# The head of a Mamba and FFN block on Trainium2: weight work ahead of the turned x, loads spread over two queues

## The chip, the cores and the metric

One Trainium2 chip, 8 NeuronCores. Each core runs the same program on 2 of the 16 sequences of x (512 tokens), with all weights repeated. The metric is the device time of the slowest core in microseconds, as the median of several runs.

## What is computed

All values are fp32. x is (16, 256, 128). Cut to what matters:

```python
xn = layernorm(x)                                    # no scale, no shift
xz = xn @ in_proj_w.T                                # 128 -> 512: x_in and z, 256 channels each
x_in = silu(causal_conv4(x_in, conv_w) + conv_b)     # 4 taps over time, per channel
dbc = x_in @ x_proj_w.T                              # delta_in (256), B (16), C (16)
delta = softplus(delta_in @ dt_proj_w.T + dt_proj_b)
h = exp(delta * A) * h + delta * B * x_in            # scan over 256 steps, 16 states a channel
y = sum_s(h * C) + D * x_in
mamba = (y * silu(z)) @ out_proj_w.T
ffn = fp4_linear(silu(fp4_linear(xn, w_gate)) * fp4_linear(xn, w_up), w_down)
out = x + mamba + ffn
```

fp4_linear rounds both operands to FP4 values with one scale for each block of 16 along the contracted dimension.

## The kernel before

The 512 tokens of a core stand as 4 tiles of 128 for the layernorm and the FFN, and as two rows of 256 steps along the free dimension for the Mamba part; the 256 inner channels are two halves of 128 partitions. The order of work is written out by hand, engine by engine, with one semaphore for each kind of event; there is no scheduler. The change lies in the head, which runs until the first scans.

**Loads.** SP (lines 264 to 278) issues x, the delta part of x_proj (xp_nat), in_proj (in_nat), the conv taps (conv_col, 4 KB in runs of 16 bytes), five loads of the FFN weights, then the B and C part of x_proj, three rows of biases and D, w_out and A. Behind a wait for GpSimd's memset it stores the zeroed c_diag (1 MB) to DRAM (line 280). ScalarE issues dt_proj alone (line 316). Three semaphores are shared: conv_in counts in_proj and conv_col, delta_in counts xp_nat and dt_proj, small_in counts five small loads.

**TensorE** (from line 758): two warm-up matmuls on the identity (WARM_UP, lines 759 to 761); the turn of dt_proj (764); the turn of three blocks of in_proj (766); the turn of the normalised x, tile by tile (773 to 776); three of the four products of x_proj with dt_proj, which fuse two projections into deltaT (778); the x product of the second channel half (785); the turn of the four scaled tap matrices (787); the fourth delta product (788); the small turns (789 to 796); and the convolution of the first half as four accumulated matmuls on shifted xnT (798). A "turn" is a transpose through the identity; fp32 matmuls show as two records each.

**ScalarE** copies what TensorE turned out of PSUM (347, 349, 355, 364, 368, 370), scales in_proj's first block by each conv tap (356), makes A (360, 362), loads activation tables (366, 380, 384), applies the silu to the second half (376) and then to the first (379), and the softplus (383).

**VectorE** does the layernorm, the block scales of x and of the FFN weights (224, 221, 222, 223; the weights' behind ffn_in, line 501), and the convolution of the second half as four steps (509, 514) with the small scale steps of x between them. **GpSimd** multiplies by those scales (225).

Behind the head: B and C are stored to DRAM and loaded back broadcast over partitions, GpSimd makes dbx (687), ScalarE the exponentials (330), VectorE the scans (554), TensorE the sum over states.

## Time and profile before

| what | us |
|---|---|
| median of 3 runs | 94.48 (94.43 to 94.72) |
| the profiled execution | 94.14 |
| its span, slowest core (core 6) | 92.3 |
| spans of the 8 cores | 90.0 to 92.3 |
| busy: TensorE, VectorE, ScalarE, GpSimd | 71.9, 73.3, 59.9, 57.5 |

The profile is of one execution. The page shows the slowest core, and the other cores can be asked for. A row of the timeline has the start, the duration, the engine and the source line, the operation with what it writes and reads, and in brackets the idle time before it and what ended that. PE is TensorE's matmuls, PEld its weight loads, DVE VectorE, ACT ScalarE, POOL GpSimd; a q behind a name is the engine's queue issuing. A merged row (x4) spans several instructions.

### The profile page before, as it was taken

Reading aid. Unit: us, or ns where it says so; the run is one execution under the profiler, and the core shown is the slowest. Engines: PE = TensorE matmul, PEld = TensorE weight load, DVE = VectorE, ACT = ScalarE, POOL = GpSimd, SP = SyncE. Lnnn points to the kernel's source line nnn. Section 1 sums busy time; section 2 is a strip of 40 time slices with the busy share of each in tenths; the row PEclk is TensorE's granted clock in tenths of the full one; section 3 lists DMA queues with packets and bytes.
Section 4 is the critical chain, followed back from the end, with each engine's and each line's share of the span. In section 5 each row is a group of like instructions: output and inputs, shape, how many; then the busy total and the mean of one; then the engine's idle time right before and its main releaser. Section 6 shows DMA issues by size and latency. Waiting matters only on the chain.

```text
span 92.3 us, 1503 instructions; the slowest of 8 cores (90.0 to 92.3 us)
## 1 busy us (share of the span) xinstructions
PE 71.9 (78%) x569; PEld 49.1 (53%) x569; DVE 73.3 (79%) x98; ACT 59.9 (65%) x105; POOL 57.5 (62%) x36
## 2 busy tenths in 40 slices
PE   3952999999599998987297089697595897998370
PEld 2220975532234534665285077586493896985260
DVE  0078274997978780499999999999999989999960
ACT  5012552979914999998755757687978999772000
POOL 6600017309799894992970879999589999930000
PEclk9999999999999999999759755799999999999999
DMA  1979910000018799868970000049000000000004
GB/s 36 274 183 248 408 75 0 0 0 0 0 28 232 236 176 344 209 181 277 312 300 32 0 7 0 0 105 346 11 0 0 0 0 0 7 0 0 0 0 114
DMA packets 6258, 9.56 MB, mean 104 GB/s; under 512 B 1510, under 2 KB 4556, under 8 KB 6124
## 3 DMA queue, kind: packets, MB, share of 16 engines
q1 hardware_dynamic: 5980, 9.22, 33.0%
q10 hardware_dynamic: 272, 0.26, 0.9%
q8 instruction: 4, 0.07, 0.3%
q14 instruction: 2, 0.02, 0.1%
HBM read 8.07 MB, written 1.41 MB: 103 GB/s over the span
## 4 chain that ended last, share of the span: by engine, by line
POOL 32%; DMA 17%; PE 14%; issue 13%; DVE 9%; ACT 5%; SPq 5%; POOLq 3%; DVEq 0%
POOL dbx L687 27%; DMA b_rows<-bc_rows_dram 8%; DMA conv_col<-in_L_attn_conv_w 8%; PE misc_ps L754 5%; DVE dbx L570 4%; DVE hs L554 4%; PE dA_ps L770 3%; POOL fp_quotients L235 3%; POOL fp_quotients L225 3%; POOLq L63 3%; PE misc_ps L877 2%; SPq L295 2%; DMA bc_rows_dram<-bc_rows 2%; PE y_ps L748 1%; ACT L380 1%
## 5 line engine op out<-in xcount | busy, mean ns | idle before, releaser
L687 POOL TENSOR_TENSOR dbx<-u,b_rows 128x1024 f32<-128x1024 f32 x14 | 34.9, 2522 | 3.9 <-DMA b_rows<-bc_rows_dram 3.3
L554 DVE TENSOR_TENSOR_SCAN hs<-dA_ps,dbx 128x512 f32<-128x512 f32 x32 | 37.0, 1203 | 0.5 <-ACT dA_ps L330 0.3
L717 PE MATMUL turn_ps<-ident,hs 128*128 128x128 f32 x112 | 18.5, 316 | 9.5 <-DVE hs L554 9.1
L330 ACT ACTIVATE dA_ps<-dt,A_col 128x510 f32<-128x510 f32 x32 | 21.7, 693 | 4.7 <-DVE hs L554 4.6
L717 PEld LDWEIGHTS turn_ps<-ident,hs 128*128 128x128 f32 x112 | 15.6, 200 | 12.4 <-DVE hs L554 10.5
L337 ACT COPY hT<-turn_ps 128x512 f32<-128x512 f32 x28 | 15.3, 588 | 3.5 <-PE turn_ps L717 3.4
L742 PE MATMUL y_ps<-hT,c_diag 128*32 128x128 f32 x224 | 8.9, 311 | 0.0
L225 POOL TENSOR_TENSOR fp_quotients<-fp_values,ffn_scale 128x1120 f32<-128x1120 f32 x1 | 2.1, 2096 | 9.8 <-DVE ffn_scale L223 9.8
L742 PEld LDWEIGHTS y_ps<-hT,c_diag 128*32 128x32 f32 x224 | 7.0, 148 | 1.4 <-issue 0.5
L760 PE MATMUL misc_ps<-ident 128*128 128x512 f32 x4 | 3.8, 1101 | 1.5 <-POOL ident L648 1.5
L463 DVE BATCH_NORM_STATS2 stats<-x_sb 128x6 f32<-128x128 f32 x4 | 0.9, 281 | 4.9 <-DMA x_sb<-in_L_attn_x 4.9
L225 POOL TENSOR_TENSOR fp_quotients<-fp_values,qh_scale 128x1408 f32<-128x1408 f32 x1 | 2.6, 2588 | 3.2 <-DVE qh_scale L223 3.2
L561 DVE TENSOR_TENSOR fp_values<-fp_values,misc_ps 128x352 f32<-128x352 f32 x3 | 1.6, 521 | 3.8 <-PE misc_ps L754 3.6
L570 DVE TENSOR_TENSOR dbx<-hs,b_rows 128x512 f32<-128x512 f32 x4 | 4.1, 1056 | 0.0
L754 PE MATMUL misc_ps<-xnT,inT 128*128 128x512 f32 x6 | 3.7, 704 | 0.0
L229 POOL TENSOR_TENSOR qx<-qx,qx_step 128x512 f32<-128x512 f32 x1 | 2.3, 2277 | 2.3 <-DVE qx_step L228 2.3
L754 PE MATMUL misc_ps<-xnT,convT 128*128 128x512 f32 x8 | 3.6, 592 | 0.0
L235 POOL TENSOR_TENSOR fp_quotients<-fp_quotients,qh_scale 128x1408 f32<-128x1408 f32 x1 | 2.6, 2593 | 1.6 <-DVE fp_quotients L233 1.6
L770 PE MATMUL dA_ps<-dtwT,xp_nat 128*128 128x256 f32 x8 | 3.4, 571 | 0.0
L872 PE MATMUL misc_ps<-downT,hqT 128*128 128x128 f32 (+1 forms) x24 | 3.0, 274 | 0.0
L342 ACT ACTIVATE rstd<-meanvar 128x4 f32<-128x4 f32 x1 | 0.2, 206 | 4.2 <-DVE meanvar L466 4.2
L224 DVE TENSOR_REDUCE ffn_scale<-fp_values 128x70 f32<-128x1120 f32 x1 | 1.3, 1319 | 2.0 <-DMA fp_values<-in_L_ffn_w_down 2.0
(148 smaller groups left out, 130.8 us busy)
## 6 DMA issues: line engine op xcount, KB each, us to landing
b_rows<-bc_rows_dram SPq DMA_DIRECT2D x10, 512.0 KB, 6.8
c_diag_dram<-c_diag SPq DMA_DIRECT2D x1, 1024.0 KB, 6.4
c_diag<-c_diag_dram SPq DMA_DIRECT2D x2, 512.0 KB, 10.0
...
```

The costliest lines, as they stand in the source:

```text
L225: by_rcp = lambda eng, sc, src, q: eng.tensor_tensor(blk(q), blk(src), wide(sc, 2), ALU.mult)
L235: by_scale = lambda eng, sc, q: eng.tensor_tensor(blk(q), blk(q), wide(sc, 1), ALU.mult)
L330: act.activation(cols(dA_ps[j % 2][:, :]), cols(dt[:, half, :]), ACT.Exp, scale=A_col[:, half, s:s + 1]).then_inc(exp_done, 1)
L337: act.copy(hT[:, n % 2, 4 * q:4 * q + 4, :].rearrange("p o d -> p (o d)"), turn_ps[q % 2][:, :]).then_inc(hT_moved, 1)
L554: dve.tensor_tensor_scan(out=hs[n % 3][:, TOK * j:TOK * j + TOK], data0=dA_ps[j % 2][:, :], data1=dbx[n % 3][:, j, :], initial=0.0, op0=AL ...
L570: dve.tensor_tensor(prod[:, j, :], hs[(STEPS - 1) % 3][:, TOK * j:TOK * j + TOK], c_rows[:, j, :], ALU.mult).then_inc(multiplied, 1)
L687: pool.tensor_tensor(dbx[n % 3][:, 2 * p:2 * p + 2, :], u[:, half, :].unsqueeze(1).broadcast_to([P, 2, TOK]), b_rows[:, SG * sg + 2 * p:SG ...
L717: last = pe.transpose(turn_ps[q % 2][:, o * P:o * P + P], cols[:, 4 * q + o, :], ident[:, :])
L742: last = pe.matmul(y, lhsT=by_off(c_diag[:, sg, :])[:, off, :], rhs=hT[:, n % 2, off, :], start=False, stop=(n in (NSG - 1, STEPS - 2) and ...
L754: last = pe.matmul(ps, lhsT=l, rhs=r, start=(k == 0), stop=(k == len(lhs) - 1))
L760: pe.matmul(misc_ps[0][:, :], lhsT=ident[:, :], rhs=ident[:, :].unsqueeze(1).broadcast_to([P, TILES, P]), start=True, stop=True)
L770: return pe.matmul(dA_ps[0][:, DI * kb:DI * kb + DI], lhsT=xp_nat[:, c, kb * P:kb * P + P], rhs=dtwT[:, c, :], start=(c == 0), stop=(c == 1))
```

## The change

WARM_UP goes from 2 to 3. in_proj, conv_col, the B and C part of x_proj, the three rows of biases and D, and A are issued by ScalarE behind dt_proj; w_out moves up to third on SP. conv_in and delta_in are split into in_in, taps_in, xp_in and dtw_in. TensorE does the dt_proj turn, the in_proj turn, all four delta products and the small turns, and then the turn of x, the turn of the taps, the x product and the convolution. ScalarE scales all four taps, copies xnT, copies the turned taps, and only then makes A. VectorE waits for taps_in ahead of the second half's convolution.

```diff
--- before.py
+++ after.py
@@ -44,7 +44,7 @@
 EXP_BITS = (128 + 1) << 23
 STEP_BITS = (22 << 23) + (1 << 22)
 SHRINK = 1.0 - 2.0 ** -22
-WARM_UP = 2
+WARM_UP = 3
 WQ = 6 * P + HID
 
 
@@ -140,8 +140,10 @@
 
 
         x_loaded = sem("x_loaded")
-        conv_in = sem("conv_in")
-        delta_in = sem("delta_in")
+        in_in = sem("in_in")
+        taps_in = sem("taps_in")
+        xp_in = sem("xp_in")
+        dtw_in = sem("dtw_in")
         small_in = sem("small_in")
         a_in = sem("a_in")
         ffn_in = sem("ffn_in")
@@ -262,20 +264,14 @@
         @block.sync
         def _(sp):
             sp.dma_start(x_sb[:, :, :], x_t).then_inc(x_loaded, 16)
-            sp.dma_start(xp_nat[:, :, :], x_proj_w[0:DI, :].rearrange("(c p) k -> p c k", p=P)).then_inc(delta_in, 16)
-            sp.dma_start(in_nat[:, :, :], in_proj_w.rearrange("(c p) k -> p c k", p=P)).then_inc(conv_in, 16)
-            sp.dma_start(conv_col[:, :, :], conv_w.rearrange("(c p) o k -> p c (o k)", p=P)).then_inc(conv_in, 16)
+            sp.dma_start(xp_nat[:, :, :], x_proj_w[0:DI, :].rearrange("(c p) k -> p c k", p=P)).then_inc(xp_in, 16)
+            sp.dma_start(wo_nat[:, :], out_proj_w).then_inc(small_in, 16)
             for m, w in enumerate((w_gate, w_up)):
                 col = 3 * m * P
                 sp.dma_start(ffn_nat[:, col:col + 2 * P].rearrange("p (c k) -> p c k", c=2),
                              w[0:2 * P, :].rearrange("(c p) k -> p c k", p=P)).then_inc(ffn_in, 16)
                 sp.dma_start(ffn_nat[0:HID - 2 * P, col + 2 * P:col + 3 * P], w[2 * P:HID, :]).then_inc(ffn_in, 16)
             sp.dma_start(ffn_nat[:, 6 * P:WQ], w_down).then_inc(ffn_in, 16)
-            sp.dma_start(xp_bc_nat[:, :], x_proj_w[DI:DI + 2 * STATES, :]).then_inc(small_in, 16)
-            for i, src in enumerate((conv_b, dt_proj_b, D)):
-                sp.dma_start(cols_nat[HALVES * i:HALVES * i + HALVES, :], src.rearrange("(c p) -> c p", p=P)).then_inc(small_in, 16)
-            sp.dma_start(wo_nat[:, :], out_proj_w).then_inc(small_in, 16)
-            sp.dma_start(A_col[:, :, :], A_log.rearrange("(c p) s -> p c s", p=P)).then_inc(a_in, 16)
             sp.wait_ge(c_sb_zeroed, 1)
             sp.dma_start(c_dram, c_diag[:, :, :]).then_inc(c_zeroed, 16)
 
@@ -313,7 +309,13 @@
         @block.scalar
         def _(act):
             act.preload_act_table_set("natural_log_exp_and_others")
-            act.dma_start(dtw_nat[:, :, :], dt_proj_w.rearrange("(c p) k -> p c k", p=P)).then_inc(delta_in, 16)
+            act.dma_start(dtw_nat[:, :, :], dt_proj_w.rearrange("(c p) k -> p c k", p=P)).then_inc(dtw_in, 16)
+            act.dma_start(in_nat[:, :, :], in_proj_w.rearrange("(c p) k -> p c k", p=P)).then_inc(in_in, 16)
+            act.dma_start(conv_col[:, :, :], conv_w.rearrange("(c p) o k -> p c (o k)", p=P)).then_inc(taps_in, 16)
+            act.dma_start(xp_bc_nat[:, :], x_proj_w[DI:DI + 2 * STATES, :]).then_inc(small_in, 16)
+            for i, src in enumerate((conv_b, dt_proj_b, D)):
+                act.dma_start(cols_nat[HALVES * i:HALVES * i + HALVES, :], src.rearrange("(c p) -> c p", p=P)).then_inc(small_in, 16)
+            act.dma_start(A_col[:, :, :], A_log.rearrange("(c p) s -> p c s", p=P)).then_inc(a_in, 16)
 
 
             def expo(n, j):
@@ -347,21 +349,21 @@
             act.copy(dtwT[:, :, :].rearrange("p c e -> p (c e)"), turn_ps[1][:, :]).then_inc(moved_dtw, 1)
             act.wait_ge(turned_in, 1)
             act.copy(inT[:, :], y_ps[1][:, 0:3 * P]).then_inc(moved_in, 1)
-            act.wait_ge(conv_in, 32)
+            act.wait_ge(in_in, 16)
+            act.wait_ge(taps_in, 16)
             for k in range(TAPS):
-                if k == 2:
-                    act.wait_ge(made["xnT"], 1)
-                    act.wait_ge(pad_zeroed, 1)
-                    act.copy(xnT[:, :, PAD:PAD + SEQ], seqs(turn_ps[0][:, :])).then_inc(moved["xnT"], 1)
                 last = act.activation(tap_nat[:, k, :], in_nat[:, 0, :], ACT.Copy, scale=conv_col[:, 0, k:k + 1])
             last.then_inc(taps_scaled, 1)
+            act.wait_ge(made["xnT"], 1)
+            act.wait_ge(pad_zeroed, 1)
+            act.copy(xnT[:, :, PAD:PAD + SEQ], seqs(turn_ps[0][:, :])).then_inc(moved["xnT"], 1)
+            act.wait_ge(turned_taps, 1)
+            act.copy(convT[:, :, :].rearrange("p k e -> p (k e)"), y_ps[0][:, :]).then_inc(moved_taps, 1)
 
             act.wait_ge(a_in, 16)
             act.activation(A_col[:, :, :], A_col[:, :, :], ACT.Exp).then_inc(a_exp, 1)
             act.wait_ge(a_exp, 1)
             act.activation(A_col[:, :, :], A_col[:, :, :], ACT.Copy, scale=-1.0).then_inc(a_ready, 1)
-            act.wait_ge(turned_taps, 1)
-            act.copy(convT[:, :, :].rearrange("p k e -> p (k e)"), y_ps[0][:, :]).then_inc(moved_taps, 1)
 
             act.preload_act_table_set("silu_and_others")
             act.wait_ge(turned_small, 1)
@@ -504,6 +506,7 @@
 
 
             dve.wait_ge(made["x"], 1)
+            dve.wait_ge(taps_in, 16)
             tap = lambda k: conv_col[:, 1, k:k + 1]
             x1 = seqs(misc_ps[1][:, :])
             dve.tensor_scalar(conv_x[:, :, :], x1, tap(TAPS - 1), None, ALU.mult).then_inc(conv_step, 1)
@@ -760,32 +763,19 @@
                 pe.matmul(misc_ps[0][:, :], lhsT=ident[:, :], rhs=ident[:, :].unsqueeze(1).broadcast_to([P, TILES, P]),
                           start=True, stop=True)
 
-            pe.wait_ge(delta_in, 32)
+            pe.wait_ge(dtw_in, 16)
             turn(turn_ps[1], [dtw_nat[:, e, c * P:c * P + P] for c in range(2) for e in range(2)]).then_inc(turned_dtw, 1)
-            pe.wait_ge(conv_in, 32)
+            pe.wait_ge(in_in, 16)
             turn(y_ps[1], [in_nat[:, c, :] for c in (1, 2, 3)]).then_inc(turned_in, 1)
 
-            def delta_weights(kb, c):
-
-                return pe.matmul(dA_ps[0][:, DI * kb:DI * kb + DI], lhsT=xp_nat[:, c, kb * P:kb * P + P], rhs=dtwT[:, c, :],
-                                 start=(c == 0), stop=(c == 1))
-
-            for t in range(TILES):
-                pe.wait_ge(ln_step, 13 + t)
-                last = pe.transpose(turn_ps[0][:, t * P:t * P + P], xn[:, t, :], ident[:, :])
-            last.then_inc(made["xnT"], 1)
+
+            pe.wait_ge(xp_in, 16)
             pe.wait_ge(moved_dtw, 1)
-            for kb, c in ((0, 0), (0, 1), (1, 0)):
-                delta_weights(kb, c)
-
-
-            plain = xnT[:, :, PAD:PAD + SEQ]
-            pe.wait_ge(moved["xnT"], 1)
-            pe.wait_ge(moved_in, 1)
-            product(misc_ps[1][:, :], [inT[:, 0:P]], [plain]).then_inc(made["x"], 1)
-            pe.wait_ge(taps_scaled, 1)
-            turn(y_ps[0], [tap_nat[:, k, :] for k in range(TAPS)]).then_inc(turned_taps, 1)
-            delta_weights(1, 1).then_inc(turned_delta, 1)
+            for kb in range(HALVES):
+                for c in range(2):
+                    last = pe.matmul(dA_ps[0][:, DI * kb:DI * kb + DI], lhsT=xp_nat[:, c, kb * P:kb * P + P], rhs=dtwT[:, c, :],
+                                     start=(c == 0), stop=(c == 1))
+            last.then_inc(turned_delta, 1)
             pe.wait_ge(small_in, 16 * 5)
             for c in range(2):
                 pe.transpose(dA_ps[1][:, 32 * c:32 * c + 32], xp_bc_nat[:, c * P:c * P + P], ident[0:32, 0:32])
@@ -794,6 +784,19 @@
                 at = 4 * STATES + 3 * HALVES + d * P
                 last = pe.transpose(dA_ps[1][:, at:at + P], wo_nat[:, d * P:d * P + P], ident[:, :])
             last.then_inc(turned_small, 1)
+
+            for t in range(TILES):
+                pe.wait_ge(ln_step, 13 + t)
+                last = pe.transpose(turn_ps[0][:, t * P:t * P + P], xn[:, t, :], ident[:, :])
+            last.then_inc(made["xnT"], 1)
+            pe.wait_ge(taps_scaled, 1)
+            turn(y_ps[0], [tap_nat[:, k, :] for k in range(TAPS)]).then_inc(turned_taps, 1)
+
+
+            plain = xnT[:, :, PAD:PAD + SEQ]
+            pe.wait_ge(moved["xnT"], 1)
+            pe.wait_ge(moved_in, 1)
+            product(misc_ps[1][:, :], [inT[:, 0:P]], [plain]).then_inc(made["x"], 1)
             pe.wait_ge(moved_taps, 1)
             product(misc_ps[0][:, :], [convT[:, k, :] for k in range(TAPS)],
                     [xnT[:, :, k:k + SEQ] for k in range(TAPS)]).then_inc(made["x"], 1)
```

## Rows read from the trace of the kernel before

**Rows 1.** The page: traffic in its 40 slices; chain by line

```profile
GB/s 36 274 183 248 408 75 0 0 0 0 0 28 232 236 176 344 209 181 277 312 300 32 0 7 0 0 105 346 11 0 0 0 0 0 7 0 0 0 0 114
...
POOL dbx L687 27%; DMA b_rows<-bc_rows_dram 8%; DMA conv_col<-in_L_attn_conv_w 8%; PE misc_ps L754 5%; DVE dbx L570 4%; DVE hs L554 4%; PE dA_ps L770 3%; POOL fp_quotients L235 3%; POOL fp_quotients L225 3%; POOLq L63 3%; PE misc_ps L877 2%; SPq L295 2%; DMA bc_rows_dram<-bc_rows 2%; PE y_ps L748 1%; ACT L380 1%
```

**Rows 2.** Core 6, the chain in order of time: start, us, what

```profile
2.28 7.04 DMA conv_col<-in_L_attn_conv_w
...
20.01 0.69 ACT x_in L379
```

**Rows 3.** The list of cores: span and mean granted TensorE clock

```profile
core 0: 92.2 us, clock 0.939
...
core 2: 90.0 us, clock 0.943
...
core 6: 92.3 us, clock 0.945
```

**Rows 4.** Core 2, timeline, 7 to 18 us

```profile
7.37 0.55 PE L748 MATMUL y_ps<-ident,in_nat 128*128 128x128 f32 x3 [0.50 <-DMA conv_col<-in_L_attn_conv_w]
...
12.04 0.20 DVE L223 TENSOR_SCALAR ffn_scale<-ffn_scale 128x70 f32<-128x70 f32 x1
...
12.26 3.60 PE L754 MATMUL misc_ps<-xnT,convT 128*128 128x512 f32 x8
12.32 2.10 POOL L225 TENSOR_TENSOR fp_quotients<-fp_values,ffn_scale 128x1120 f32<-128x1120 f32 x1 [8.53 <-DVE ffn_scale L223]
...
12.81 1.65 DVE L221 TENSOR_SCALAR qx_scale<-qx_scale 128x32 f32<-128x32 f32 x1
...
17.38 0.67 ACT L379 ACTIVATE x_in<-misc_ps,small_T 128x512 f32<-128x512 f32 x1
```

**Rows 5.** Core 0, timeline, VectorE and ScalarE

```profile
12.39 0.20 DVE L223 TENSOR_SCALAR ffn_scale<-ffn_scale 128x70 f32<-128x70 f32 x1
...
18.64 0.69 ACT L379 ACTIVATE x_in<-misc_ps,small_T 128x512 f32<-128x512 f32 x1 [0.50 <-PE misc_ps L754]
```

**Rows 6.** Core 6, timeline of TensorE: start, us, engine, line [idle before]

```profile
1.53 3.78 PE L760 MATMUL misc_ps<-ident 128*128 128x512 f32 x4 [1.53 <-POOL ident L648]
6.42 1.12 PE L748 MATMUL turn_ps<-ident,dtw_nat 128*128 128x128 f32 x4 [1.10 <-DMA xp_nat<-in_L_attn_x_proj_w]
9.36 0.90 PE L748 MATMUL y_ps<-ident,in_nat 128*128 128x128 f32 x3 [1.83 <-DMA conv_col<-in_L_attn_conv_w]
...
16.37 3.60 PE L754 MATMUL misc_ps<-xnT,convT 128*128 128x512 f32 x8
```

**Rows 7.** Core 7, timeline, TensorE's two marks

```profile
9.28 0.90 PE L748 MATMUL y_ps<-ident,in_nat 128*128 128x128 f32 x3 [1.17 <-DMA conv_col<-in_L_attn_conv_w]
...
15.13 3.60 PE L754 MATMUL misc_ps<-xnT,convT 128*128 128x512 f32 x8
```

**Rows 8.** Core 7, stretches: PE, PEld, DVE, ACT, POOL busy, PEclk, DMA share, GB/s

```profile
6.20:9.30 3.10, 0.68 (x5) 0.44 (x5) 2.07 (x13) 0.88 (x3) 0.00 (x0) 0.90 0.84 214
9.30:11.00 1.70, 1.70 (x8) 1.70 (x9) 1.67 (x6) 0.78 (x3) 0.00 (x0) 0.50 0.92 309
```

**Rows 9.** Core 6, timeline of VectorE, 11 to 19 us

```profile
11.05 1.32 DVE L224 TENSOR_REDUCE ffn_scale<-fp_values 128x70 f32<-128x1120 f32 x1 [1.96 <-DMA fp_values<-in_L_ffn_w_down]
...
13.26 0.20 DVE L223 TENSOR_SCALAR ffn_scale<-ffn_scale 128x70 f32<-128x70 f32 x1
15.05 0.75 DVE L509 TENSOR_SCALAR conv_x<-misc_ps,conv_col 128x512 f32<-128x512 f32 x1 [1.59 <-PE misc_ps L754]
15.72 0.17 DVE L221 TENSOR_SCALAR qx_scale<-qx_scale 128x32 f32<-128x32 f32 x1
...
17.45 0.74 DVE L514 SCALAR_TENSOR_TENSOR conv_x<-misc_ps,conv_col,conv_x 128x506 f32<-128x506 f32 x1
```

**Rows 10.** Core 6, timeline of ScalarE and its queue, 0 to 7 us

```profile
0.77 0.48 ACTq L316 DMA_DIRECT2D dtw_nat<-in_L_attn_dt_proj_w  x1
6.19 0.21 ACT L342 ACTIVATE rstd<-meanvar 128x4 f32<-128x4 f32 x1 [4.17 <-DVE meanvar L466]
```

## The prediction

> **What bounds the kernel now.** I read the page's chain first [rows 1]: its largest parts are GpSimd's dbx products and the transfers that feed them, which this change does not touch; but 8% of the span is a wait for conv_col, a transfer of 4 KB. The chain in order of time puts that wait at 2.28 to 9.32 us, and the first half's silu, fed by the convolution on TensorE, at 20.01 [rows 2]. So the change works on the head, up to this silu; I call its start S. Does time won in the head reach the end? The list of cores answers [rows 3]: core 6 has S at 20.01 and a span of 92.3, 72.3 us behind S; core 2 has S at 17.38 [rows 4] and 90.0, 72.6 behind; core 0 has 18.64 [rows 5] and 92.2, 73.6 behind. Behind S nearly everything shifts one for one; core 0 has 1 us more there in this execution. The sum is therefore over S, core by core, and the slowest core counts.
>
> What sets S in core 6? TensorE's rows [rows 6]: the turn of in_proj sits behind conv_in, a semaphore for in_proj and conv_col together, and starts at 9.36. From there to the start of the four-tap convolution (16.37) is a stretch of 7.0 us of TensorE work without a wait of weight, and the convolution takes 3.60, to 19.97. Core 2 got its conv_col at 7.37 and did the same stretch in 4.9 us, to 12.26 [rows 4]; core 7 in 5.85, from 9.28 to 15.13 [rows 7]. The instructions are the same; the clock is not. Core 7's granted clock was 0.50, the 1.2 GHz level, from 9.3 to 11.0 us, after TensorE had been busy for only 0.68 of the 3.1 us before [rows 8]. Core 6 has the in_proj turn at 0.90 us against 0.55 in core 2.
>
> Core 2 also shows what comes next when TensorE is early. Its convolution was over at 15.86, yet S is 17.38. VectorE had finished the scales of the FFN weights at 12.24 (call it F), and only then turned to the second half's convolution, behind which ScalarE's silus stand. Meanwhile GpSimd began its 2.10 us product at 12.32, and a VectorE scale over 32 elements took 1.65 us, to 14.46, where its like in core 6 takes 0.17 [rows 4, 9]. So S there is F + 5.14. F comes from w_down's landing: in core 6 the scan for the largest values waited 1.96 us for it and F is 13.46 [rows 9].
>
> The Trainium skill (SBUF — State Buffer, "SBUF: two separate sides") has the pair of ports that VectorE and GpSimd share as an exclusive lock, held for an instruction; the 1.65 us row agrees, as it ends with GpSimd's.
>
> **The change, part by part.** *Third warm-up matmul.* Two take 3.78 us, to 5.31 [rows 6], so a third costs 1.9 at this rate, 0.9 at twice the rate: TensorE is free at 6.2 to 7.2 us. The dt_proj turn, now waiting only for its own semaphore, had started at 6.42, so it may be up to 0.8 later. This is hidden: ScalarE's copy behind it is needed only after the in_proj turn at 9. Its use is to shorten the idle time ahead of that turn.
>
> *Separate semaphores.* The in_proj turn no longer waits for conv_col. The trace gives no landing of in_proj alone. Bounds: if one lagging DMA engine carried both, the gain is about 0.1; if in_proj landed as early as core 2's pair, 2.0 (9.36 less 7.37). 4 KB right behind it in the same queue speak for the near end; I take 0.1. ScalarE's tap scaling does wait for conv_col, but taps are turned last now, about 4 us behind the in_proj turn, so a conv_col 2 us later is still covered; VectorE's new wait for it is covered in the same way.
>
> *Queues.* Seven loads leave SP's queue for ScalarE's and w_out goes up to third in SP's. ScalarE's issue takes 0.48, eight make 4 us, over by about 4.8, and its first waiting instruction starts at 6.19 [rows 10]: hidden. The c_diag store is now issued 3 us sooner, behind w_down in the same queue, and nobody waits for it before B and C have been stored: nothing, or a little contention. w_out and, from the other queue, the 32 KB for B and C and the 16 KB of A now move ahead of or beside w_down: 176 KB. At the page's 183 to 248 GB/s in the second and third full slices [rows 1] that is 0.7 to 1.0 us; a second queue can fill the dip in that row, so the lower bound is 0. I take 0.5 for F.
>
> *Order on TensorE.* All four delta products and the five small turns go ahead of the turned x, and the x product comes right ahead of the convolution. The instructions in the stretch are the same, so its length changes by the clock alone. xn was wanted right behind the in_proj turn, near 10 us, and is wanted near 12 now: a late x no longer counts. The small turns now stand ahead of x and need five loads; unmoved they were never waited for, and here they are issued 3 to 5 us sooner: nothing, but if one were late everything behind would be. What does cost: the x product used to end 1.3 us ahead of the convolution (15.05 against 16.37), now together with its start. From the product's end VectorE's half takes 3.14 (15.05 to 18.19) [rows 9] and its silu, of the size of that at S, 0.7 [rows 2], so with the gaps S comes 3.9 behind it, while TensorE's half would allow 3.65: plus 0.25.
>
> *Order on ScalarE.* The tap copy passes ahead of the two small operations on A, which now stand in front of the table load: 0.5 us, beside the 3.60 of the convolution. At nothing; if that cover were gone, 0.5.
>
> *Clock.* Bounds for the stretch: 4.9 (core 2, fast throughout) and 7.0 (core 6). With the third warm-up a core is busy into 6.2 to 7.2 but then idle again until 9.3. I take core 7's 5.85, one slow piece: idle time before the turn remains and is like core 7's.
>
> **Sum.** Core 6: 9.36 - 0.1 + 5.85 + 3.9 = 19.0 by TensorE; 13.46 + 0.5 + 5.14 = 19.1 by VectorE. S falls from 20.01 to 19.1, by 0.9. Core 0: F was 12.59 [rows 5]; 12.59 + 0.5 + 5.14 = 18.2 against 18.64, by 0.4, and its span becomes 91.8. So core 6 hands the role of slowest to a core that was never as late, and of 0.9 us only 0.4 to 0.5 is seen. I take 0.4: the execution 94.14 (span 92.3, so 1.8 lies around it) becomes 93.7, and since it stood 0.3 below the median of 94.48, the median becomes 94.1. About 0.3% (0.28 us) is what a measurement here can tell.
>
> **Rivals.** *More is won*: the clock stays at 2.4 GHz through the stretch and w_down is no later. Then F alone decides: core 0 17.7, down 0.9, so 93.5. Core 2 is for it, the idle time before 9.3 against. 0.15.
>
> *Nothing seen*: w_down lands a full 1.0 later. Core 0: 12.59 + 1.0 + 5.14 = 18.7, as before: 94.5. For it, the 176 KB; against it, the dip. The same outcome if in_proj was what lagged and the clock falls just as before. 0.25.
>
> *Slower*: two queues with backlog share the DMA engines, so that in_proj, second in ScalarE's, must share with xp, w_out and the first gate block. SP starts first; 0.2 MB more could pass before in_proj is complete, at 215 GB/s 0.9 us. The in_proj turn starts at 10.25, the idle time grows and the stretch is 6.4 (between cores 7 and 6): S = 10.25 + 6.4 + 3.9 = 20.55, time 95.0. It decides from the point where start plus stretch exceeds 16.1. For it: transfers fill these stretches. Against: in the old queue in_proj stood behind x and xp, here behind dt_proj alone. 0.20. The Trainium skill (DMA: Bandwidth & Descriptors, "Issuing engines are not separate DMA queues") says that loads started from several engines interleave on the same 16 DMA engines and save only issue time: by that, this rival or the one before, 95.0 or 94.5.
>
> The forecast has the remaining 0.40.
>
> **How the numbers follow.** The range runs from 93.3 (the larger win, without core 0's extra 1 us behind S, which may be this execution's chance) to 95.0 (the slower rival's price), leaving about 2 in 10 out. Around 94.1 some 0.7 of the forecast lies beyond 0.28 us: 0.28, with 0.15 from the larger win and 0.03 from the third case gives faster 0.46. Same: 0.11 of the forecast, 0.20, 0.02: 0.33. Slower: 0.21.
>
> **What would show it.** Right: the in_proj turn near 9.2 and waiting for in_nat; the stretch under 6.5 in most cores; S close to F + 5.1 in the slow cores; w_down's wait ending about 0.5 later; spans 72.3 to 73.6 behind S. Wrong: an in_proj turn at 10 or later; a wait of the small turns on their loads; a convolution that waits for the tap copy; S set by ScalarE; or a stretch of 4.9 in all cores, which would say that the third warm-up is worth more than I gave it.

## The result, and the profile after

The change made the kernel slower. Before 94.60 us (median of 4 runs, 94.43 to 94.93), after 95.69 (4 runs, 95.44 to 96.06): a ratio of 1.0129, 95% interval 1.0084 to 1.0173. The forecast was 94.1, the range 93.3 to 95.0. The profiled execution took 95.44. All ratios here compare executions without a disturbed core, but the traces of e1_warm, e2_semaphores, e2_x_ahead, e2_warm_scales and e4_conv_late come from executions that count as slow, and the ratio of e4_conv_late rests on two undisturbed ones.

Of the list of cores, three rows that answer to [rows 3]:

```profile
core 0: 93.0 us, clock 0.943
...
core 2: 93.2 us, clock 0.945
...
core 6: 93.6 us, clock 0.927
```

Seven of the eight cores take 92.6 to 93.6 us, core 3 takes 90.5. So it is not one unlucky core: the mean over the cores rose from 91.60 to 92.88, by as much as the slowest, from 92.3 to 93.6.

First core 6, on which the prediction's sum was made. Timeline after, TensorE and the silu on ScalarE, to be read against [rows 2, 6]:

```profile
1.53 5.49 PE L763 MATMUL misc_ps<-ident 128*128 128x512 f32 x6 [1.53 <-POOL ident L651]
6.81 0.66 PE L751 MATMUL turn_ps<-ident,dtw_nat 128*128 128x128 f32 x4
8.96 0.55 PE L751 MATMUL y_ps<-ident,in_nat 128*128 128x128 f32 x3 [1.49 <-DMA in_nat<-in_L_attn_in_proj_w]
12.99 1.13 PE L757 MATMUL misc_ps<-xnT,inT 128*128 128x512 f32 x2 [0.24 <-ACT xnT L359]
13.96 3.60 PE L757 MATMUL misc_ps<-xnT,convT 128*128 128x512 f32 x8
...
19.00 0.67 ACT L381 ACTIVATE x_in<-misc_ps,small_T 128x512 f32<-128x512 f32 x1
```

VectorE of the same core after, against [rows 9]:

```profile
11.45 1.32 DVE L226 TENSOR_REDUCE ffn_scale<-fp_values 128x70 f32<-128x1120 f32 x1 [2.00 <-DMA fp_values<-in_L_ffn_w_down]
...
13.66 0.20 DVE L225 TENSOR_SCALAR ffn_scale<-ffn_scale 128x70 f32<-128x70 f32 x1
14.16 0.75 DVE L512 TENSOR_SCALAR conv_x<-misc_ps,conv_col 128x512 f32<-128x512 f32 x1 [0.30 <-PE misc_ps L757]
14.83 1.25 DVE L223 TENSOR_SCALAR qx_scale<-qx_scale 128x32 f32<-128x32 f32 x1
...
17.59 0.74 DVE L517 SCALAR_TENSOR_TENSOR conv_x<-misc_ps,conv_col,conv_x 128x506 f32<-128x506 f32 x1
18.25 1.12 DVE L228 TENSOR_SCALAR fp_steps<-fp_quotients 128x1120 int32<-128x1120 int32 x1
```

The turn of in_proj starts at 8.96 and takes 0.55, the convolution on TensorE starts 2.4 us sooner than before, and S is 19.00 where the sum said 19.0 by TensorE and 19.1 by VectorE. But the core takes 93.6 us. VectorE's last convolution step ends at 18.33; before it ended at 17.45 + 0.74 = 18.19 [rows 9]. I call this end E. S fell by 1.0 and E did not fall at all: the x product came 0.9 sooner, and the small step beside GpSimd's product took 1.25 us instead of 0.17. What stands behind E shows in the timeline of GpSimd. Core 6 before:

```profile
17.58 1.06 POOL L225 TENSOR_TENSOR qx<-xn,qx_scale 128x512 f32<-128x512 f32 x1 [1.93 <-DVE qx_scale L223]
20.89 2.28 POOL L229 TENSOR_TENSOR qx<-qx,qx_step 128x512 f32<-128x512 f32 x1 [2.25 <-DVE qx_step L228]
...
29.50 1.05 POOL L235 TENSOR_TENSOR qx<-qx,qx_scale 128x512 f32<-128x512 f32 x1
30.81 2.36 POOL L687 TENSOR_TENSOR dbx<-u,b_rows 128x1024 f32<-128x1024 f32 x1 [0.26 <-DMA b_rows<-bc_rows_dram]
```

Core 6 after:

```profile
21.03 2.27 POOL L231 TENSOR_TENSOR qx<-qx,qx_step 128x512 f32<-128x512 f32 x1 [2.25 <-DVE qx_step L230]
...
29.63 1.06 POOL L237 TENSOR_TENSOR qx<-qx,qx_scale 128x512 f32<-128x512 f32 x1
30.85 4.66 POOL L690 TENSOR_TENSOR dbx<-u,b_rows 128x1024 f32<-128x1024 f32 x2 [0.16 <-DMA b_rows<-bc_rows_dram]
```

This is a chain that nowhere passes through S: the rounding steps that VectorE does right behind its convolution (from 18.25) feed GpSimd's product at 21.03, five more rows of quantisation products follow with little idle time, and then comes the first dbx product on b_rows, at 30.85 against 30.81. This chain has a fixed length: from E to the end of the last quantisation product it is 12.36 or 12.37 us in all eight cores after (12.36 to 12.38 before). So the 1 us that S had gained could not bring the first dbx product forward by more than the 0.16 us that GpSimd waited for b_rows. The transfer itself was issued 0.8 us sooner (25.45 for 26.23) and landed no sooner, at 30.7 both times; why it took longer is open.

It does not say why core 6 takes 1.3 us longer. That loss comes later. TensorE, VectorE and GpSimd of core 6 before, and after:

```profile
32.10 2.15 PE L754 MATMUL misc_ps<-xnT,inT 128*128 128x512 f32 x4
37.96 0.52 DVE L561 TENSOR_TENSOR fp_values<-fp_values,misc_ps 128x352 f32<-128x352 f32 x1 [3.64 <-PE misc_ps L754]
51.10 2.59 POOL L225 TENSOR_TENSOR fp_quotients<-fp_values,qh_scale 128x1408 f32<-128x1408 f32 x1 [3.22 <-DVE qh_scale L223]
```

```profile
33.37 3.62 PE L757 MATMUL misc_ps<-xnT,inT 128*128 128x512 f32 x4
40.37 0.52 DVE L564 TENSOR_TENSOR fp_values<-fp_values,misc_ps 128x352 f32<-128x352 f32 x1 [5.50 <-PE misc_ps L757]
52.11 2.59 POOL L227 TENSOR_TENSOR fp_quotients<-fp_values,qh_scale 128x1408 f32<-128x1408 f32 x1 [4.61 <-DVE qh_scale L225]
```

GpSimd's product on qh_scale is the mark that the end follows: the span ends 41.2 to 41.6 us behind its start in every core of both executions. It waits for VectorE, which waits for TensorE's FFN products, and in core 6 after these came 2.4 us later, because the matmuls ahead of them ran at the 1.2 GHz level (granted clock 0.50 from 31 to 37 us, shown with e3_filler below). Cores 1 and 7 have the same, core 4 about half of it (0.72 there). The remaining four cores show what the change costs without it.

Core 2, which had been early in the execution before, shows that cost. TensorE, VectorE, ScalarE and GpSimd of core 2 after, against [rows 4]:

```profile
10.32 0.90 PE L751 MATMUL y_ps<-ident,in_nat 128*128 128x128 f32 x3 [2.98 <-DMA in_nat<-in_L_attn_in_proj_w]
...
15.89 1.13 PE L757 MATMUL misc_ps<-xnT,inT 128*128 128x512 f32 x2 [0.24 <-ACT xnT L359]
16.85 3.60 PE L757 MATMUL misc_ps<-xnT,convT 128*128 128x512 f32 x8
...
17.05 0.75 DVE L512 TENSOR_SCALAR conv_x<-misc_ps,conv_col 128x512 f32<-128x512 f32 x1 [2.24 <-PE misc_ps L757]
...
19.45 0.74 DVE L517 SCALAR_TENSOR_TENSOR conv_x<-misc_ps,conv_col,conv_x 128x506 f32<-128x506 f32 x1
...
20.85 0.67 ACT L381 ACTIVATE x_in<-misc_ps,small_T 128x512 f32<-128x512 f32 x1
...
31.50 1.06 POOL L237 TENSOR_TENSOR qx<-qx,qx_scale 128x512 f32<-128x512 f32 x1
32.52 2.37 POOL L690 TENSOR_TENSOR dbx<-u,b_rows 128x1024 f32<-128x1024 f32 x1
```

VectorE idles 2.24 us for the x product, E is 20.19 (16.71 in this core before), and GpSimd goes straight from its last quantisation product into dbx at 32.52 (29.04 before), with no wait for b_rows: 3.5 us later at both ends of the chain, and 3.2 in the span.

The same marks as means over the 8 cores of each profiled execution, read from the cores' timelines. I is the start of the in_proj turn, C that of the convolution on TensorE, F the end of VectorE's scales of the FFN weights, R the start of GpSimd's first dbx on b_rows.

| kernel | I | C | F | E | S | R | span mean | time against before (95%) |
|---|---|---|---|---|---|---|---|---|
| before | 8.99 | 15.27 | 13.03 | 17.62 | 19.09 | 30.03 | 91.6 | |
| after | 9.21 | 14.97 | 13.89 | 18.76 | 19.43 | 31.19 | 92.9 | 1.0129 (1.0084 to 1.0173) |
| e1_warm | 9.25 | 15.06 | 13.42 | 18.00 | 19.10 | 30.48 | 91.6 | 0.9915 (0.9874 to 0.9956) |
| e1_order | 8.91 | 15.82 | 13.07 | 19.15 | 19.82 | 31.55 | 92.8 | 1.0170 (1.0123 to 1.0216) |
| e1_queues | 9.67 | 16.22 | 14.37 | 18.85 | 19.95 | 31.27 | 92.6 | 1.0114 (1.0065 to 1.0163) |
| e1_queues_warm | 9.52 | 14.74 | 14.29 | 18.79 | 19.61 | 31.20 | 92.7 | 1.0056 (1.0015 to 1.0097) |
| e2_semaphores | 8.75 | 15.97 | 13.17 | 17.89 | 19.61 | 30.48 | 91.8 | 0.9977 (0.9929 to 1.0025) |
| e2_w_out_back | 9.11 | 15.79 | 13.69 | 18.17 | 19.43 | 30.63 | 92.0 | 1.0047 (1.0015 to 1.0078) |
| e2_x_ahead | 9.68 | 16.83 | 14.30 | 19.10 | 20.63 | 31.79 | 93.0 | 1.0103 (1.0021 to 1.0185) |
| e2_warm_scales | 9.27 | 14.95 | 13.64 | 16.98 | 18.58 | 29.35 | 91.3 | 0.9965 (0.9926 to 1.0004) |
| e3_x_late | 9.10 | 15.48 | 13.30 | 18.91 | 19.57 | 31.27 | 92.8 | 1.0111 (1.0056 to 1.0165) |
| e3_warm4 | 8.96 | 13.80 | 13.12 | 17.59 | 18.26 | 29.93 | 91.4 | 0.9964 (0.9926 to 1.0001) |
| e3_filler | 9.16 | 14.60 | 13.85 | 18.52 | 19.18 | 30.85 | 92.6 | 1.0146 (1.0091 to 1.0201) |
| e3_in_on_sp | 9.85 | 16.61 | 13.94 | 18.64 | 20.25 | 31.36 | 92.2 | 1.0073 (1.0041 to 1.0105) |
| e4_conv_late | 9.04 | 17.32 | 13.28 | 17.89 | 20.96 | 31.82 | 94.0 | 1.0239 (1.0167 to 1.0311) |
| e4_after_scales | 9.41 | 15.34 | 14.43 | 18.73 | 19.40 | 30.66 | 91.9 | 1.0063 (1.0022 to 1.0104) |
| e4_warm4_scales | 8.90 | 13.88 | 13.44 | 16.45 | 17.52 | 28.37 | 89.8 | 0.9821 (0.9771 to 0.9872) |

From before to after S rose by 0.34 us, E by 1.14, R by 1.16, the mean span by 1.28. Behind R the mean is almost unchanged (61.6 us before, 61.7 after): cores 1, 6 and 7 with their slow clock take 1.3 us more there in the mean, the other five 0.6 less. In all eight cores after, S is E + 0.67, ScalarE's silu of the second half standing between them; before, that held in core 2 alone, and in the others the end of the convolution on TensorE set S. So in the changed kernel E heads both chains, the one through S too. The marks are of one execution each, and which cores get their loads late changes from one to the next; the ratio is from the repeated runs.

### The profile page after: what moved, and what is told of

It reads as the page before. It is cut to its first block, busy times and chain, and to the rows that moved or that the text cites. A ratio compares the mean times of both kernels' runs of the same rounds, so it can differ in the third digit from the quotient of the medians.

```text
span 93.6 us, 1510 instructions; the slowest of 8 cores (90.5 to 93.6 us)
## 1 busy us (share of the span) xinstructions
PE 72.6 (78%) x571; PEld 49.1 (52%) x571; DVE 73.3 (78%) x98; ACT 60.6 (65%) x105; POOL 57.4 (61%) x36
## 4 chain that ended last, share of the span: by engine, by line
POOL 32%; DMA 18%; issue 15%; DVE 14%; PE 9%; ACT 5%; SPq 3%; POOLq 3%; DVEq 0%
POOL dbx L690 26%; DMA in_nat<-in_L_attn_in_proj_w 8%; DMA b_rows<-bc_rows_dram 8%; DVE dbx L573 4%; DVE hs L557 4%; POOL fp_quotients L237 3%; POOL fp_quotients L227 3%; POOLq L63 2%; PE y_ps L807 2%; DVE conv_x L517 2%; SPq L291 2%; PE dA_ps L776 2%; PE misc_ps L880 2%; DMA bc_rows_dram<-bc_rows 2%; ACT L386 1%
## 5 line engine op out<-in xcount | busy, mean ns | idle before, releaser
L720 PE MATMUL turn_ps<-ident,hs 128*128 128x128 f32 x112 | 17.6, 305 | 9.0 <-DVE hs L557 8.5
L720 PEld LDWEIGHTS turn_ps<-ident,hs 128*128 128x128 f32 x112 | 14.8, 198 | 11.7 <-DVE hs L557 9.8
L763 PE MATMUL misc_ps<-ident 128*128 128x512 f32 x6 | 5.5, 1088 | 1.5 <-POOL ident L651 1.5
L757 PE MATMUL misc_ps<-xnT,inT 128*128 128x512 f32 x6 | 4.7, 922 | 0.2 <-ACT xnT L359 0.2
L763 PEld LDWEIGHTS misc_ps<-ident 128*128 128x128 f32 x6 | 1.9, 328 | 3.6 <-issue 2.1
L546 DVE TENSOR_TENSOR dbx<-u,turn_ps 128x512 f32<-128x512 f32 x2 | 1.4, 688 | 2.4 <-PE turn_ps L834 2.4
L807 PE MATMUL y_ps<-x_in,deltaT 128*128 128x512 f32 x4 | 2.0, 611 | 1.7 <-ACT x_in L378 1.7
```

Source lines behind the costliest of these rows:

```text
L720: last = pe.transpose(turn_ps[q % 2][:, o * P:o * P + P], cols[:, 4 * q + o, :], ident[:, :])
L757: last = pe.matmul(ps, lhsT=l, rhs=r, start=(k == 0), stop=(k == len(lhs) - 1))
L763: pe.matmul(misc_ps[0][:, :], lhsT=ident[:, :], rhs=ident[:, :].unsqueeze(1).broadcast_to([P, TILES, P]), start=True, stop=True)
L807: last = pe.matmul(y_ps[1][:, :], lhsT=deltaT[:, k, 0:P], rhs=x_in[:, k, :], start=(i == 0), stop=(i == 1))
```

## The experiments

**One part of the change at a time.** The theories at this point: the loss is in the loads (two queues), in the orders (the x product late), or in the clock.

e1_warm:

```diff
-WARM_UP = 2
+WARM_UP = 3
```

> Only WARM_UP goes from 2 to 3. Theory A (the order on TensorE costs: the x product now ends with the start of the four-tap convolution, 1.5 us later relative to it, and VectorE's convolution end E sets when GpSimd can start dbx): this run is not slower than before, ratio 0.995 to 1.000, as the clock in the stretch behind the in_proj turn is granted a little more. Theory B (two queues make in_proj and w_down late): the same as A here, 0.995 to 1.000. Theory C (the third warm-up shifts the slow clock into the FFN input products at 32 to 38 us): 1.005 to 1.013.

Ratio 0.9915, better than any of the three expected: the third warm-up by itself makes the kernel faster, and it is not what slows the change.

e1_order: the change's orders on TensorE and ScalarE on the old loads and semaphores.

```diff
+            pe.wait_ge(small_in, 16 * 5)
...
+            for t in range(TILES):
+                pe.wait_ge(ln_step, 13 + t)
...
+            product(misc_ps[1][:, :], [inT[:, 0:P]], [plain]).then_inc(made["x"], 1)
             pe.wait_ge(moved_taps, 1)
```

> Only the orders on TensorE and ScalarE are the new ones; loads, queues, semaphores and the two warm-up matmuls as before. Theory A: most of the loss is here, ratio 1.010 to 1.020, with E 1.5 us or more behind its place against the convolution's start; the small turns may add a wait, since their loads are still issued last (landing near 11.5 us). Theory B: no loss beyond the wait of the small turns, 1.000 to 1.005. Theory C: 1.000.

Ratio 1.0170, above the whole change's 1.0129, though the intervals overlap. I and F are as before, E is 1.5 us later, S 0.7. In the cores' timelines TensorE does not wait for the small loads.

e1_queues: the loads and semaphores of the change with the old orders and two warm-ups.

```diff
+            sp.dma_start(wo_nat[:, :], out_proj_w).then_inc(small_in, 16)
...
+            act.dma_start(in_nat[:, :, :], in_proj_w.rearrange("(c p) k -> p c k", p=P)).then_inc(in_in, 16)
+            act.dma_start(conv_col[:, :, :], conv_w.rearrange("(c p) o k -> p c (o k)", p=P)).then_inc(taps_in, 16)
```

> Only the queues and the separate semaphores are the new ones; the orders on TensorE and ScalarE and the warm-up as before. Theory A: the same as before or a little faster, 0.992 to 1.003, as the in_proj turn starts 0 to 0.5 us earlier. Theory B: 1.008 to 1.013, with the in_proj turn 0.5 us or more later and w_down's wait ending 0.5 us later. Theory C: 1.000.

Ratio 1.0114. Timeline of its core 6, TensorE and VectorE:

```profile
10.34 0.90 PE L752 MATMUL y_ps<-ident,in_nat 128*128 128x128 f32 x3 [2.92 <-DMA in_nat<-in_L_attn_in_proj_w]
...
12.46 1.32 DVE L226 TENSOR_REDUCE ffn_scale<-fp_values 128x70 f32<-128x1120 f32 x1 [1.80 <-DMA fp_values<-in_L_ffn_w_down]
```

Against 9.36 and 11.05 before [rows 6, 9], in_proj is about 1.0 us later and w_down 1.4; in the means I is 0.7 and F 1.3 later.

e1_queues_warm: the same with WARM_UP = 3, that is the change without its orders.

```diff
-WARM_UP = 2
+WARM_UP = 3
```

> The changed kernel with the old orders on TensorE and ScalarE: new queues and semaphores and three warm-up matmuls. Theory A: the loss is gone, 0.990 to 1.002 of the kernel before. Theory B: 1.008 to 1.013. Theory C: 1.005 to 1.013, and slower than the run with new queues and two warm-up matmuls.

Ratio 1.0056, between what A and B said, and not slower than e1_queues as C said. The orders, put on top of it, bring it to 1.0129 (the intervals overlap a little). The three parts multiplied, 0.9915 x 1.0170 x 1.0114, would give 1.020: they overlap. That a core which waits longer for w_down has less to lose by a late x product would explain it; no run separates this.

**Which piece of the queues, which piece of the order.**

e2_semaphores: conv_in and delta_in split as in the change, and nothing else.

```diff
-        conv_in = sem("conv_in")
-        delta_in = sem("delta_in")
+        in_in = sem("in_in")
+        taps_in = sem("taps_in")
+        xp_in = sem("xp_in")
+        dtw_in = sem("dtw_in")
```

> The kernel before with only the separate semaphores; each load in its old queue and place, two warm-up matmuls, old orders. If one lagging DMA engine carries in_proj and conv_col both, the in_proj turn starts at most 0.2 us earlier and the ratio is 0.998 to 1.001; if conv_col alone was late, the turn starts 0.5 to 2 us earlier: 0.985 to 0.995. The loss of the queues run (1.011) must then lie in the queues and not here.

Ratio 0.9977, its interval holds 1: no difference that was measured. The in_proj turn comes 0.24 us sooner in the mean. So most of the 8% for conv_col in the page's chain was the landing of in_proj, which heads the chain under its own name once the semaphores are split (core 6 after, the chain in order of time: start, us, what):

```profile
1.29 7.62 DMA in_nat<-in_L_attn_in_proj_w
```

e2_w_out_back: e1_queues with w_out's load behind w_down's on SP.

```diff
-            sp.dma_start(wo_nat[:, :], out_proj_w).then_inc(small_in, 16)
             for m, w in enumerate((w_gate, w_up)):
...
             sp.dma_start(ffn_nat[:, 6 * P:WQ], w_down).then_inc(ffn_in, 16)
+            sp.dma_start(wo_nat[:, :], out_proj_w).then_inc(small_in, 16)
```

> The run with new queues and semaphores alone (1.011), but w_out back behind w_down on SP. Theory E (w_out's 128 KB ahead of w_down make F, the end of the weights' scales, late): F falls from a mean of 14.4 to about 13.8 and the ratio to 1.003 to 1.007. Theory G (the loads on the second queue share the DMA engines and make both in_proj and w_down late): F and the in_proj turn (mean 9.7) stay, ratio 1.009 to 1.013.

Ratio 1.0047, F back from 14.37 to 13.69, I from 9.67 to 9.11, as theory E said of F: by these values w_out ahead of the FFN weights is over half of what the queues cost. The two intervals meet (1.0065 to 1.0163, 1.0015 to 1.0078), so the share is not sharp.

e2_x_ahead: the change with the turned x and its product moved up.

```diff
+            for t in range(TILES):
+                pe.wait_ge(ln_step, 13 + t)
+                last = pe.transpose(turn_ps[0][:, t * P:t * P + P], xn[:, t, :], ident[:, :])
+            last.then_inc(made["xnT"], 1)
             pe.wait_ge(small_in, 16 * 5)
...
+            product(misc_ps[1][:, :], [inT[:, 0:P]], [plain]).then_inc(made["x"], 1)
+            pe.wait_ge(taps_scaled, 1)
```

> The changed kernel, with the turn of x ahead of the small turns and the x product ahead of the turned taps; nothing else. Theory A (the order costs because the x product ends with the convolution's start, which puts E, the end of VectorE's convolution, 3.3 us or more behind that start, against 1.8 before): the product ends 1.2 us or more ahead of the convolution again, and the ratio falls from 1.013 to what queues and warm-up give with the old order, 1.003 to 1.008. Rival D (the order costs through the convolution itself, all weight work ahead of it): no change, 1.011 to 1.015.

Inconclusive. E - C went from 3.8 back to 2.3, as the order should make it, but C itself came 1.9 us later (loads in this execution were late, I 0.5 and F 0.4 later, and the tap copy now has no x product beside it; how much each takes was not separated), so E did not fall; the interval 1.0021 to 1.0185 holds the ratio of the whole change.

e2_warm_scales: before, with three warm-ups, the three small scale steps of x right behind its scan for the largest values and GpSimd's product for x ahead of that for the weights.

```diff
-WARM_UP = 2
+WARM_UP = 3
...
-            largest(dve, *X_[0:2]).then_inc(qx_v, 1)
+            scales(qx_v, *X_[0:2])
...
-                dve.wait_ge(qx_v, k)
-                (small_scale, small_rcp, small_shrink)[k - 1](dve, qx_scale).then_inc(qx_v, 1)
```

> The kernel before with three warm-up matmuls and the three small scale steps of x, with GpSimd's product on x, ahead of the wait for the FFN weights instead of between the steps of VectorE's convolution. Theory A (E and GpSimd's chain behind F set the time, with a small step of up to 1.65 us that waits for GpSimd's product): E falls by 1 us or more in most cores, GpSimd's first dbx product starts earlier, ratio 0.975 to 0.988. Rival H (the convolution's own end at S sets the time, not E): as with the third warm-up alone, 0.990 to 0.995.

Ratio 0.9965, outside what either theory said. The mean E fell by 0.6 us, S by 0.5, and the mean span by only 0.3. It is no better than e1_warm: one of two bounds was moved further than the other, or the two runs differ by chance; this pair does not say which.

**E by itself, S by itself.** The theory now: the end is the later of two chains, one headed by E through GpSimd's quantisation products, one by S through the B and C rows.

e3_x_late: before, with the x product moved and nothing else.

```diff
-            product(misc_ps[1][:, :], [inT[:, 0:P]], [plain]).then_inc(made["x"], 1)
             pe.wait_ge(taps_scaled, 1)
...
+            product(misc_ps[1][:, :], [inT[:, 0:P]], [plain]).then_inc(made["x"], 1)
             pe.wait_ge(moved_taps, 1)
```

> The kernel before with one move: the x product goes from behind the turn of x to right ahead of the four-tap convolution, as in the changed kernel. The stretch's work is the same. Theory A (the place of the x product is what the new order costs): E minus the convolution's start goes from 1.8 to 3.3 us in the cores where GpSimd's product is over, GpSimd's first dbx product starts about 1 to 1.5 us later, ratio 1.008 to 1.016. Rival D (the rest of the weight work ahead of x costs): E and GpSimd move by less than 0.5 us, ratio 0.998 to 1.004.

Ratio 1.0111, E 1.3 us later, S 0.5. Core 6 of it, TensorE, VectorE, ScalarE, GpSimd:

```profile
14.92 1.02 PE L754 MATMUL misc_ps<-xnT,inT 128*128 128x512 f32 x2
15.79 3.60 PE L754 MATMUL misc_ps<-xnT,convT 128*128 128x512 f32 x8
...
15.99 0.75 DVE L509 TENSOR_SCALAR conv_x<-misc_ps,conv_col 128x512 f32<-128x512 f32 x1 [2.54 <-PE misc_ps L754]
...
18.38 0.74 DVE L514 SCALAR_TENSOR_TENSOR conv_x<-misc_ps,conv_col,conv_x 128x506 f32<-128x506 f32 x1
...
19.79 0.67 ACT L379 ACTIVATE x_in<-misc_ps,small_T 128x512 f32<-128x512 f32 x1
...
30.43 1.06 POOL L235 TENSOR_TENSOR qx<-qx,qx_scale 128x512 f32<-128x512 f32 x1
31.45 2.36 POOL L687 TENSOR_TENSOR dbx<-u,b_rows 128x1024 f32<-128x1024 f32 x1
```

Here S is 0.22 sooner than in core 6 before and E 0.93 later, 19.12: GpSimd's dbx is 0.64 later, and follows its own product without a wait for b_rows. In the eight cores GpSimd waits at most 0.12 us for b_rows, and S is E + 0.67 in each: the move made E set S as well.

e4_conv_late: before, with two matmuls on the identity between the x product and the turn of the taps. E should stay, S should move.

```diff
+            for _ in range(2):
+                pe.matmul(y_ps[0][:, :], lhsT=ident[:, :], rhs=ident[:, :].unsqueeze(1).broadcast_to([P, TILES, P]),
+                          start=True, stop=True)
             pe.wait_ge(taps_scaled, 1)
```

> The kernel before with two more matmuls on the identity between the x product and the turn of the taps, 0.86 us each at the fast clock; they hold up the four-tap convolution and S by about 1.7 us and leave the x product and so E where they were. If two bounds lie side by side (span about E + 73.9 or S + 72.5, whichever is later; before 91.5 and 91.6), S decides: mean span 93.3, ratio 1.012 to 1.020. If E alone sets the end: 0.998 to 1.003.

Ratio 1.0239, somewhat above the range; its interval, 1.0167 to 1.0311, reaches into it. The mean E is 0.3 later, S 1.9. Core 0 of it:

```profile
14.95 1.88 PE L787 MATMUL y_ps<-ident 128*128 128x512 f32 x4
...
18.18 3.60 PE L754 MATMUL misc_ps<-xnT,convT 128*128 128x512 f32 x8
...
17.55 0.74 DVE L514 SCALAR_TENSOR_TENSOR conv_x<-misc_ps,conv_col,conv_x 128x506 f32<-128x506 f32 x1
...
21.82 0.69 ACT L379 ACTIVATE x_in<-misc_ps,small_T 128x512 f32<-128x512 f32 x1 [0.50 <-PE misc_ps L754]
...
29.95 1.06 POOL L235 TENSOR_TENSOR qx<-qx,qx_scale 128x512 f32<-128x512 f32 x1
32.52 2.35 POOL L687 TENSOR_TENSOR dbx<-u,b_rows 128x1024 f32<-128x1024 f32 x1 [1.52 <-DMA b_rows<-bc_rows_dram]
```

Now GpSimd is done at 31.01 and waits 1.52 us for b_rows. All eight cores wait for b_rows, 0.26 to 2.12 us. With e3_x_late this shows both bounds: there next to no wait for b_rows and E decides, here a long one and S decides. Two cores of this execution took 97.5, 76.3 behind S, so the mean span of the table is high; the other six have a mean span of 92.8, 71.9 behind their mean S of 20.9.

e4_after_scales: the change with the scale steps and the GpSimd order of e2_warm_scales.

```diff
-            largest(dve, *X_[0:2]).then_inc(qx_v, 1)
+            scales(qx_v, *X_[0:2])
```

> The changed kernel with the small scale steps of x and GpSimd's product on x ahead of the wait for the FFN weights; order, queues and warm-up of the change stay. E minus the convolution's start falls from 3.8 to 2.7 to 3.0 us (no small step between the four, none that waits for GpSimd). By the theory that E sets the end of the changed kernel, the mean of E falls from 18.8 to about 17.8 and the ratio from 1.013 to 0.999 to 1.006. If the convolution or the queues bound it otherwise, it stays at 1.009 to 1.015.

Ratio 1.0063 against 1.0129 for the change: about half of the loss came back, though the intervals overlap (1.0022 to 1.0104, 1.0084 to 1.0173). E - C fell from 3.8 to 3.4, less far than expected, and R fell by 0.5, but the mean E itself did not fall (18.73), since in_proj and w_down landed later in this execution (I 9.41, F 14.43). The sign is that of the theory; the size of the step is not separated from the loads.

e4_warm4_scales: before, with WARM_UP = 4 and the same scale steps. Both E and S should fall, and neither part of the change's loads or orders is in it.

```diff
-WARM_UP = 2
+WARM_UP = 4
...
-            largest(dve, *X_[0:2]).then_inc(qx_v, 1)
+            scales(qx_v, *X_[0:2])
```

> The kernel before with four warm-up matmuls and the scale steps of x ahead of the wait. With two bounds, four warm-ups moved S (19.1 to 18.3) but left E at 17.6; with the scale steps out of the way E should be 16.7 or less and S about 17.9, so the mean span 90.6 and the ratio 0.983 to 0.991. If something behind the head absorbs an earlier E, 0.993 to 0.999.

Ratio 0.9821, 93.11 us against 94.61 in the same runs: faster than both kernels, and a little better than expected. Core 6 of it, VectorE, ScalarE, GpSimd:

```profile
8.97 0.18 DVE L221 TENSOR_SCALAR qx_scale<-qx_scale 128x32 f32<-128x32 f32 x1
...
12.96 2.31 DVE L512 SCALAR_TENSOR_TENSOR conv_x<-misc_ps,conv_col,conv_x 128x510 f32<-128x510 f32 x3
...
16.70 0.69 ACT L379 ACTIVATE x_in<-misc_ps,small_T 128x512 f32<-128x512 f32 x1 [0.51 <-PE misc_ps L752]
...
27.20 6.98 POOL L685 TENSOR_TENSOR dbx<-u,b_rows 128x1024 f32<-128x1024 f32 x3
```

VectorE's last three convolution steps stand together, with E at 15.27, and the small step takes 0.18 because it runs at 8.97, ahead of any GpSimd product. The mean E fell by 1.2 us and S by 1.6, and the mean span by 1.8.

**The clock.** e3_warm4: before with WARM_UP = 4 alone.

```diff
-WARM_UP = 2
+WARM_UP = 4
```

> The kernel before with four warm-up matmuls, which keep TensorE busy to 7.9 to 8.7 us. If the idle time ahead of the in_proj turn is what lets the clock fall in the stretch, the stretch is 5.0 to 5.5 us in most cores and the ratio at most that of the third warm-up alone (0.992), 0.983 to 0.993. If the dt_proj turn, now 1.5 us later and with it ScalarE's copy, holds the stretch up, 0.995 to 1.005.

Ratio 0.9964, in the range of the second case, but not for its reason: the stretch C - I is 4.8 us (6.3 before), as the first case said, and S falls by 0.8, but E stays at 17.59: TensorE alone could not move it, and nearly nothing arrives. S is E + 0.67 in all eight cores here. The pair with e4_warm4_scales says that E must fall too.

e3_filler: in the change, cores 1, 6 and 7 had a slow stretch behind the head, as this row of core 6 shows (31 to 37 us: length, PE, PEld, DVE, ACT, POOL busy, PEclk, DMA share, GB/s):

```profile
31.00:37.00 6.00, 6.00 (x14) 3.11 (x13) 3.22 (x4) 5.05 (x9) 5.70 (x3) 0.50 0.84 242
```

Before, this core had 1.00 there. These three cores take 74.4 to 74.6 behind S where cores 0, 2, 3 and 4 take 72.1 to 72.9, and core 5 73.7. The theory was that a gap of TensorE between the gate and the up turns makes the clock fall, so a matmul was put into it:

```diff
+            pe.matmul(turn_ps[0][:, :], lhsT=ident[:, :], rhs=ident[:, :].unsqueeze(1).broadcast_to([P, TILES, P]),
+                      start=True, stop=True)
```

> The changed kernel with one more matmul on the identity, between the turns of the gate and the up weights near 28 us, its result never read. In the changed kernel three cores had a granted clock of 0.50 from 31 to 37 us and 2 us more behind the copy of B and C than the rest. If TensorE's idle time near 28 us does this, fewer cores show 0.50 there and the ratio falls from 1.013 to 1.003 to 1.009. If it is not the cause, 1.011 to 1.017.

In this run's execution all eight cores show 1.00 from 31 to 37 us, and the ratio is 1.0146: nothing came back. In core 6 VectorE's wait now ends at 38.30 (40.37 in the change), yet its span only falls from 93.6 to 93.0. So the theory of TensorE's gap agrees with the clock of this one execution, and as the main cause of the loss it fell: it says which cores were the slowest in that one execution, not why all are slower. The test is not quite clean, as the filler itself takes about 1 us of TensorE's time.

e3_in_on_sp: e2_w_out_back with in_proj's load back as the third on SP, to see whether in_proj's own place costs.

```diff
-            act.dma_start(in_nat[:, :, :], in_proj_w.rearrange("(c p) k -> p c k", p=P)).then_inc(in_in, 16)
```

> The run with the new queues and w_out behind w_down (1.0047), but in_proj back on SP's queue as its third load; the taps, biases, D, A, B and C parts stay on ScalarE's. Theory G (in_proj on the second queue shares engines with x, xp and the gate weights): the in_proj turn comes 0.2 us or more earlier in the mean (9.1 to 8.9 or less), ratio 0.997 to 1.002. If the small loads beside w_down cost, no change: 1.003 to 1.007.

Ratio 1.0073 against 1.0047, I 9.85 against 9.11: no gain, rather the reverse, and the intervals overlap. That in_proj on ScalarE's queue is what costs the rest was not supported.

Set beside e2_semaphores, this run says more. The two kernels differ in one thing: the six small loads (taps, B and C part, three rows, A; 55 KB) go out from ScalarE's queue right behind dt_proj instead of from SP's, the taps behind in_proj and the rest behind w_down. The ratio goes from 0.9977 (0.9929 to 1.0025) to 1.0073 (1.0041 to 1.0105), and the in_proj turn starts at 9.30 us or later in every core, against 9.18 at the latest. So moving the small loads by itself costs about 1%. The store of c_diag is also issued sooner by it (6.41 for 8.26 us in core 6); no run separates the two.

## Why the prediction was wrong

*What bounds it.* "Behind S nearly everything shifts one for one ... The sum is therefore over S" was the error from which the rest follows. Span less S was nearly constant in cores 6 and 2 for two different reasons: in core 6 the chain from S was the later one (GpSimd's wait for b_rows at 30.81), in core 2 the chain from E, with S at E + 0.67. Core 0, 1 us off, is explained by neither mark. Before, the mean span is 72.5 behind S and 74.0 behind E, and both were close to deciding; a change that moves only one for the better gains little (e3_warm4: 0.4%), one that moves only one for the worse pays (e3_x_late, e4_conv_late).

*The step that failed* is this one, the sum over S alone, and with it "Order on TensorE", priced "plus 0.25". The prediction had the facts, the product 1.3 us ahead of the convolution and 3.14 us of VectorE's work behind it, and asked of them only when S comes. It did not ask who else waits for VectorE: GpSimd's quantisation products, 12.36 us from E to their end. E - C went from 2.35 to 3.79 in the mean, 1.4 us; by itself the move costs 1.1% (e3_x_late), the orders together 1.7% (e1_order), some 1.0 and 1.6 us instead of 0.25.

*Queues* was mis-sized, the second step that failed. In core 6 F came 0.4 later (0.5 was taken) and in_proj 0.4 sooner. But over the cores I rose by 0.2 where minus 0.1 was taken, and F by 0.9; with the queues alone 0.7 and 1.3. By themselves the queues have the ratio 1.0114. Putting w_out back gives over half of it back, and moving the six small loads, for which the sum had nothing at the in_proj turn, costs about 1% in the kernel without w_out's move. These shares add up to more than the whole. The slower rival (95.0) had this mechanism, and core 2 came out as it was priced: 10.32 for 10.25, a stretch of 6.5 for 6.4, S 20.85 for 20.55. That rival had the sign and lacked the second loss. The Trainium skill (DMA: Bandwidth & Descriptors, "Issuing engines are not separate DMA queues") says that loads started from two engines interleave on the same DMA engines, and that a second one saves issue time alone. The runs agree in so far as nothing came sooner: with the new queues by themselves I went from 8.99 to 9.67. How the transfers interleave no run here shows.

*Semaphores*: 0.1 was taken; I moved by 0.24 in the mean and no change of the time was measured: right.

*Warm-up and clock*: the stretch was taken as 5.85 in core 6 and is 5.00 there, 5.76 in the mean; dt_proj's turn in core 6 starts 0.39 later, hidden. Right in kind, and too small: by itself the warm-up gives 0.85%.

*ScalarE's order* and *the small turns' loads*: no wait on either in core 6 (0.24 us for the copy of xnT is the largest), as said.

*S = F + 5.14* held where F led: core 6, 13.86 to 19.00, and cores 1, 3 and 7. That the sum's two figures for S in core 6, 19.0 and 19.1, met the measured 19.00 is right by the second; the first came out in part by luck, since the convolution started at 13.96 where the sum has 15.1, and S came 5.0 us behind that start instead of 3.9. The 128x32 step that runs beside GpSimd's 2.10 us product took 1.25 there, against 1.65 and 0.17 in [rows 4, 9], and 0.18 once it is out of GpSimd's way.

So two losses (orders 1.7%, queues 1.1% by themselves) overlap, and one gain (0.85%) stands against them; together they come to the measured 1.3%. What stays open: why small loads on the second queue hold up in_proj, and why the order costs 1.7% by itself where the x product's place gives 1.1. The intervals overlap there; the stretch C - I is 6.9 us in e1_order and 6.4 in e3_x_late.
